# First pass of a graph network: paired one-hots and subtractions, and scatters with a bound

**Trace summary.** One profiled execution on the slowest core, in us unless ns is written; L12 is line 12 of the kernel. 1 busy time (PEld: TensorE's weight loads), 2 busy tenths in 40 slices (PEclk: granted clock), 3 DMA queues, 4 the chain that ended last, 5 costly groups with the idle time before them and its releaser, 6 DMA issues. The chain is left out here.

```text
span 9739.0 us, 220514 instructions
## 1 busy us (share of the span) xinstructions
PE 6999.0 (72%) x65965; PEld 5612.2 (58%) x65965; DVE 6984.0 (72%) x11424; ACT 4638.6 (48%) x13918; POOL 5214.0 (54%) x6131
## 2 busy tenths in 40 slices
PE   9777666776667666799666866685678766867777
PEld 8655444554545455699544744573456545766666
DVE  6544444444444577799877977797779577979997
ACT  0244444444444566644576057505750675069820
POOL 0255555555555455533465556564655455648864
PEclk9999555555555555555566976696669667955587
DMA  9455655555322588744577977796789578936686
GB/s 336 98 147 159 156 148 152 160 148 152 83 65 67 163 291 287 229 122 122 167 268 267 359 244 268 282 356 209 267 288 349 183 265 282 356 133 231 230 315 212
DMA packets 1102379, 2097.87 MB, mean 215 GB/s; under 512 B 392650, under 2 KB 570826, under 8 KB 1101610
## 3 DMA queue, kind: packets, MB, share of 16 engines
q1 hardware_dynamic: 774326, 1166.49, 40.6%
q0 software_dynamic: 224928, 663.45, 17.9%
q10 hardware_dynamic: 102612, 261.44, 8.1%
HBM read 1162.29 MB, written 928.60 MB: 215 GB/s over the span
## 5 line engine op out<-in xcount | busy, mean ns | idle before, releaser
L519 POOL DMA_INDIRECT messages_in_parts<-WORK,goal x1850 | 1994.5, 1078 | 1215.0 <-ACT WORK L704 702.5
L495 POOL DMA_INDIRECT edge_rows<-WORK x1664 | 1598.9, 961 | 1675.0 <-DVE WORK L1130 1188.9
L950 PE MATMUL psum<-BIG,WORK 128*128 x11840 | 1594.5, 305 | 898.8 <-ACT WORK L704 515.7
L1247 DVE TENSOR_TENSOR WORK<-WORK,psum 128x1024 bf16<-128x1024 uint8 x1480 | 1706.1, 1215 | 641.8 <-remote 572.2
L704 ACT CAST WORK<-psum 128x432 bf16<-128x432 f32 (+1 forms) x4440 | 1760.8, 553 | 625.1 <-remote 412.8
L950 PEld LDWEIGHTS psum<-BIG,WORK 128*128 128x128 bf16 x11840 | 1140.5, 131 | 1352.3 <-issue 903.0
L544 POOL TENSOR_TENSOR BIG<-BIG,WORK 128x48 f32 x2220 | 1195.0, 538 | 989.0 <-ACT WORK L720 390.5
L574 ACT ACTIVATE BIG<-psum,minus 128x128 f32<-128x128 f32 (+3 forms) x1664 | 876.6, 527 | 1462.4 <-remote 778.5
L1044 DVE TENSOR_TENSOR WORK<-lane_k,slot_part 128x1024 bf16<-128x1024 bf16 x2220 | 1549.2, 730 | 24.1 <-remote 13.5
L978 PE MATMUL psum<-WORK 128*128 128x144 bf16 x14800 | 1260.9, 236 | 328.7 <-DVE WORK L1044 271.4
L864 PE MATMUL psum<-WORK 99*128 99x128 bf16 (+3 forms) x1664 | 773.1, 465 | 865.9 <-ACT BIG L574 692.5
(11 more groups left out here) (183 smaller groups left out, 10338.6 us busy)
## 6 DMA issues: line engine op xcount, KB each, us to landing
WORK<-messages_in_parts SPq DMA_DIRECT2D x1850, 288.0 KB, 4.5
WORK<-parts_by_slot SPq DMA_DIRECT2D x444, 640.0 KB
messages_in_parts<-BIG ACTq DMA_DIRECT2D x37, 2880.0 KB
WORK<-blocks_by_edge SPq DMA_DIRECT2D x416, 256.0 KB
edge_rows<-BIG ACTq DMA_DIRECT2D x1, 76960.0 KB, 246.5
BIG<-edge_rows SPq DMA_DIRECT2D x74, 1040.0 KB
BIG<-whole_messages SPq DMA_DIRECT2D x370, 193.5 KB, 2.4
whole_messages<-BIG ACTq DMA_DIRECT2D x37, 1920.0 KB
```

Of the source, the lines that this page charges most:

```text
L495: pool.indirect_dma_start(rows_dram, bass.IndirectOffsetOnAxis(ap=at_stage[g][:, j:j + 1], axis=0), row_buf[g][:, j, :], None).then_inc(s_ ...
L519: pool.indirect_dma_start(unit_dram, bass.IndirectOffsetOnAxis(ap=goal[1 - d][:, t:t + 1], axis=0), msg[c].rearrange("p k f -> p (k f)"), ...
L950: m = pe.matmul(o, select[c % GB][:, k, :], V3[:, ds(b * W3, W3)], start=True, stop=True)
L1247: m = v.tensor_tensor(SEL[c % GB], part_of_batch, here_p.to_broadcast([128, T * K]), ALU.is_equal)
```

**Starting point.**

| | before |
|---|---|
| time, median of 3 runs | 9703.59 us (9676.33 to 9720.55) |
| time of the profiled execution | 9740.71 us |
| span of the profile | 9739.0 us |
| VectorE busy | 6984.0 us (72%) |
| TensorE busy | 6999.0 us (72%) |
| ScalarE busy | 4638.6 us (48%) |
| GpSimd busy | 5214.0 us (54%) |
| DMA, mean over the span | 215 GB/s, 2097.87 MB |
| first pass, select stage | about 3310 to 4075 us |
| first pass, sum stage | about 4079 to 4684 us |

**Computes.**

```python
m = relu(x[src] + edge_attr)                      # first pass: "edge"
x = layernorm(x + (1 + eps) * x + segment_sum(m, dst))
h = x                                             # two passes: "plain"
for _ in range(2):
    h = segment_sum(w[:, None] * h[dst], src)     # w = dinv[src] * dinv[dst]
x = layernorm(x + h)
h = relu(segment_sum(x[src], dst) @ w_rel1 + x @ w_root1 + b1)     # two "plain" passes
x = layernorm(x + segment_sum(h[src], dst) @ w_rel2 + h @ w_root2 + b2)
xw = x @ w                                        # last pass: "weight"
x = layernorm(x + relu(segment_sum(edge_weight[:, None] * xw[src], dst) + b))
```

**Patch.** In the sum stage of the first pass VectorE makes the one-hots, the rests and the low parts of two neighbouring batches by one instruction each, over operands with a further dimension of two, and all three have ten buffers, which lie in the same places of memory as five pairs. VectorE waits for both batches of a pair at once and signals two at the end. The matmuls read the new buffers. In all six select stages the indirect DMA is given a bound: rows whose place is past U - 1 are left out and no longer written.

```diff
@@ scratch memory @@
-        rest_w = [carve(128, [K * D]) for _ in range(GB)]
-        z_low = [carve(128, [K, D], BF16) for _ in range(GB)]
+        rest_at = used[0]
+        rest_w = [carve(128, [K * D]) for _ in range(RING)]
+        low_at = used[0]
+        z_low = [carve(128, [K, D], BF16) for _ in range(RING)]
+        z_middle = [upper(r) for r in rest_w]
+        used[0] = rest_at + GB * (K * D + K * D // 2)
...
+        onehot_pairs = [WORK[:, k * T * K:(k + 1) * T * K].bitcast(BF16).rearrange("p (a m k) -> p a m k", a=2, k=K)
+                        for k in range(GB)]
...
@@ scatters (GpSimd), select stages; the same edit for z_dram in the first pass @@
                         pool.indirect_dma_start(
                             unit_dram, bass.IndirectOffsetOnAxis(ap=goal[1 - d][:, t:t + 1], axis=0),
-                            msg[c].rearrange("p k f -> p (k f)"), None).then_inc(s_store[c], 16)
+                            msg[c].rearrange("p k f -> p (k f)"), None, bounds_check=U - 1, oob_is_err=False).then_inc(s_store[c], 16)
@@ sum stage of the first pass, TensorE @@
-                                for f, a in enumerate((z_high[c], z_middle[c % GB], z_low[c % GB])):
-                                    m = pe.matmul(bank[c % GB][:, 0:D], onehot[c % GB][:, :, k], a[:, k, :],
+                                for f, a in enumerate((z_high[c], z_middle[c], z_low[c])):
+                                    m = pe.matmul(bank[c % GB][:, 0:D], onehot_pairs[c // 2][:, c % 2, :, k], a[:, k, :],
@@ the same stage, VectorE @@
                 def take_rest(t):
 
-                    dve.wait_ge(s_relu, t + 1)
-                    wait_past(dve, s_sum, t + (q * BATCHES - (GB - 1)))
-                    v.tensor_tensor(rest[t % GB], z[t % RING], z_high[t % RING], ALU.subtract).then_inc(s_rest, 1)
+                    dve.wait_ge(s_relu, t + 2)
+                    wait_past(dve, s_sum, t + 2 - RING)
+                    k = t % RING // 2
+                    v.tensor_tensor(rest_pairs[k], z_pairs[k], z_high_pairs[k], ALU.subtract).then_inc(s_rest, 2)
+
+                def take_onehots(t):
+
+                    dve.wait_ge(s_mcopied, t + 2)
+                    wait_past(dve, s_sum, t + 2 - RING)
+                    v.tensor_tensor(onehot_pairs[t % RING // 2], lane_mk.unsqueeze(1).to_broadcast([P, 2, P, K]),
+                                    slot_part[d][:, t:t + 2, :].unsqueeze(2).to_broadcast([P, 2, P, K]), ALU.is_equal).then_inc(s_oh, 2)
 
                 def take_low(t):
 
-                    dve.wait_ge(s_rest, t + 1 + cut_before(q))
-                    v.tensor_tensor(z_low[t % GB], rest[t % GB], z_middle[t % GB], ALU.subtract).then_inc(s_low, 1)
...
+                    dve.wait_ge(s_rest, t + 2)
+                    k = t % RING // 2
+                    v.tensor_tensor(low_pairs[k], rest_pairs[k], middle_pairs[k], ALU.subtract).then_inc(s_low, 2)
+
+                if kind == "edge":
+                    for t in range(0, BATCHES + 2, 2):
+                        if t < BATCHES:
+                            take_rest(t)
+                        if t >= 2:
+                            take_onehots(t - 2)
+                        if t < BATCHES:
+                            take_low(t)
```

More of the change, by code:

```diff
@@ L214, in gnn_program @@
         used[0] = GB * T * K // 2 + 2 * GB * T * K // 4
-        rest_w = [carve(128, [K * D]) for _ in range(GB)]
-        z_low = [carve(128, [K, D], BF16) for _ in range(GB)]
+        rest_at = used[0]
[4 more added lines that the diff above has]
+        used[0] = rest_at + GB * (K * D + K * D // 2)
         shift = [carve(128, [GB, NBX]) for _ in range(4)]
         group_u8 = [carve(K * GB, [T], U8) for _ in range(2)]
-        rest = [r.rearrange("p (k f) -> p k f", f=D) for r in rest_w]
-        z_middle = [upper(r) for r in rest_w]
         select = [s.rearrange("p (k u) -> p k u", k=K) for s in SEL]
         onehot = [s.rearrange("p (m k) -> p m k", k=K) for s in SEL]
+        onehot_pairs = [WORK[:, k * T * K:(k + 1) * T * K].bitcast(BF16).rearrange("p (a m k) -> p a m k", a=2, k=K)
+                        for k in range(GB)]
+        rest_pairs = [WORK[:, rest_at + k * 2 * K * D:rest_at + (k + 1) * 2 * K * D] for k in range(GB)]
+        low_pairs = [WORK[:, low_at + k * K * D:low_at + (k + 1) * K * D].bitcast(BF16).rearrange("p (a n) -> p a n", a=2)
+                     for k in range(GB)]
+        z_pairs = [H[:, k * 2 * ZROW:(k + 1) * 2 * ZROW].rearrange("p (a n) -> p a n", a=2)[:, :, 0:K * D] for k in range(GB)]
+        z_high_pairs = [H[:, k * 2 * ZROW:(k + 1) * 2 * ZROW].bitcast(BF16).rearrange("p (a n h) -> p a n h", a=2, h=2)
+                        [:, :, 0:K * D, 1] for k in range(GB)]
+        middle_pairs = [r.bitcast(BF16).rearrange("p (a n h) -> p a n h", a=2, h=2)[:, :, :, 1] for r in rest_pairs]
+        rest_pairs = [r.rearrange("p (a n) -> p a n", a=2) for r in rest_pairs]
         z_row = [H[:, j * ZROW:(j + 1) * ZROW] for j in range(RING)]
@@ L528, in _ @@
                             z_dram, bass.IndirectOffsetOnAxis(ap=goal[1 - d][:, t:t + 1], axis=0),
-                            z_row[c].bitcast(I32), None).then_inc(s_store[c], 16)
+                            z_row[c].bitcast(I32), None, bounds_check=U - 1, oob_is_err=False).then_inc(s_store[c], 16)
                 if q == 0:
@@ L1316, in take_rest @@
                 def take_rest(t):
-                    dve.wait_ge(s_relu, t + 1)
-                    wait_past(dve, s_sum, t + (q * BATCHES - (GB - 1)))
-                    v.tensor_tensor(rest[t % GB], z[t % RING], z_high[t % RING], ALU.subtract).then_inc(s_rest, 1)
-                def take_low(t):
-                    dve.wait_ge(s_rest, t + 1 + cut_before(q))
-                    v.tensor_tensor(z_low[t % GB], rest[t % GB], z_middle[t % GB], ALU.subtract).then_inc(s_low, 1)
-                late = 1 if kind == "edge" else 0
@@ L1340, in _ @@
+                for t in range(BATCHES + 3 if kind != "edge" else 0):
+                    if t < BATCHES:
+                        wait_past(dve, s_sum, t + (q * BATCHES - (GB - 1)))
+                        equal(onehot[t % GB], lane_mk, slot_part[d][:, t, :]).then_inc(s_oh, 1)
+                    if t % 2 == 1 and 0 <= t - 3 < BATCHES:
                         reduce_pair(t - 3)
```

**Estimate beforehand.** VectorE's 1.63 us a batch bounded the first sum, then TensorE's 1.46. Gains of 55 there, 30 in the first scatter stage and 80 in four plain ones sum to 165 us: 9540 us predicted, range 9390 to 9680.

**Effect.** The edit cost 3.5% of the run time.

| | before | after |
|---|---|---|
| median (range, runs) | 9695.49 us (9670.98 to 9725.41, 10) | 10039.3 us (9988.68 to 10078.38, 10) |
| ratio after / before, 95% interval | | 1.0347 [1.0323, 1.0372] |
| span of the profiled execution | 9739.0 us | 9985.9 us |
| first pass, sum stage (first to last matmul) | 605 us | 882 us |
| first pass, select stage (first to last scatter) | 761 us | 752 us |

The kernel became slower by 344 us. The sum stage that was to gain lost 277 us, and the four plain select stages lost 61 together. The two profiles differ by 247 us only. Between the passes after's execution was quicker: from the last matmul of the fourth pass's sum to the first scatter of the fifth pass it took 55 us at a granted TensorE clock of 0.80, where before's took 82 us at 0.52, and the next such stretch and the end of the kernel were shorter by 28 and 27 us.

What follows compares the result with a forecast made beforehand.

Steps and rivals of the forecast that it cites:

- That VectorE set the pace of the first sum stage: First pass's sum: VectorE has no gap, 150.0 us busy of 150.0, one batch each 1.63 us.
- The prices of the paired instructions: First pass's sum: comparison of 2048 about 1150 ns, paired subtractions saving some 0.03 us each; VectorE 1.4 to 1.5 us.
- TensorE's 1.46: First pass's sum: 24 matmuls need 1.46 us a batch, which takes over from VectorE as the pace.
- That the stage's pace would be the work of its busiest engine: First pass's sum: 1.63 to about 1.48 us a batch, times 370 batches, 55 us gained.
- the 165 us forecast as gained: Whole kernel: 55 us in the first pass's sum, 30 and 80 in select stages, 165 us together.
- A third of the rows dropped: All six scatter stages: cells need 31,000 of 47,360 rows; a third are dropped, the last quarter of batches wholly.
- That less traffic would cut the waits: Select stages: less traffic cuts "remote" waits, 30 us in the first, 20 in each of four plain, none in the weighted.
- the 30 forecast: First select stage: 30 us gained from less scatter traffic.
- The bound makes the scatter longer: Scatters on GpSimd: 0.4 us more each would lose the five later passes 0.1 us a batch, 185 us.
- the way to the other side: Strongest case against: the bound lengthens every scatter, kernel ends near 9830 us; slower was given 0.05.
- the rival: Five later passes: longer scatters on GpSimd lose 185 us, kernel near 9830 us; slower was given 0.05.

**Why the prediction was wrong.**

The main cause of the 344 us is a ring of waits that the pairing closed in the sum stage of the first pass. ScalarE takes the sum of a batch four batches behind the one that it cuts at zero; an instruction of VectorE for batches t and t + 1 therefore waits for TensorE's sum of t - 4, and the one-hots that TensorE needs next stand behind it in VectorE's order. TensorE and VectorE then take turns, 4.8 us for two batches against 3.3. The stage went from 605 to 882 us. With ScalarE six batches behind instead, and nothing else changed, it took 565 us and the kernel 9721 instead of 10039; with ScalarE left as it was and VectorE's one-hots put ahead of the subtraction that waits, 583 us. And the kernel before, without pairs or bound, went from 605 to 702 us in this stage when ScalarE took its sums two batches behind. The remaining loss is in the select stages, 56 us in all; it came with the bound on one chip, and on a second it did not show.

- **That VectorE set the pace of the first sum stage, 1.63 us a batch,** was right: with the paired instructions and the ring opened it is still busy all of the time, now at 1.53 us.
- **The prices of the paired instructions** were mis-sized, a little: 1150 ns forecast for the one-hots of two batches, 1218 measured; VectorE 1.4 to 1.5 us a batch forecast, 1.53 measured; so TensorE's 1.46 never took over, and the pairs are worth 40 us, not 55. Summed by their durations VectorE's instructions went from 1.86 to 1.64 us a batch, but the overlap at their edges went from 0.24 to 0.12, since half as many instructions follow one another; 0.10 us were left. The Trainium skill ("VectorE: DVE Perf Modes", section "The TRN2 errata — SBUF-src ops pay a fixed extra latency per instruction") gives (N + 151) / 0.96 ns for a float32 tensor_tensor addition of N elements; from it I estimate 957 ns for 768 and 557 for 384. The traces of these subtractions agree for the pair that starts after a wait, 959, and nearly for the single one, 547; a pair directly behind another instruction shows 1037 to 1042. The same section says that one large tile pays the exposed latency once, where small ones pay it each; here part of it was already hidden, since three instructions of 1864 ns in sum passed in 1625.
- **That the stage's pace would be the work of its busiest engine (1.63 to about 1.48 us, times 370 batches, 55 us gained)**: this step failed. It took the busy engine's own work as the stage's new pace and did not ask whether its waits would still be met in time. A wait for two batches instead of one, a rest for two batches ahead of the one-hots, and the other engine's distance of four batches were all in the diff or the code. Added up along the ring, they give 4.8 us for two batches. The step missed by 277 + 55 = 332 us, of the 509 between the 165 us forecast as gained and the 344 lost.
- **A third of the rows dropped** was right: the scatters wrote 663.45 MB before and 446.16 after. The six select stages' share of the first is 619 MB (47,360 rows, of 1548 bytes in the first pass and 2304 in five), and 217 is 35% of it.
- **That less traffic would cut the waits, 110 us in five select stages**: this step failed too. In after the six select stages lost 56 us together (the first gained 9, the four plain ones lost 61, the weighted one 4), so the step missed by 166. The bound was put alone into the kernel before, once dropping the rows and once set so high that it drops none: the plain stages took 601 to 607 us with the dropping and 602 to 606 with all bytes written. The prediction read the waits for "remote" as transfers short of DMA bandwidth. Near the end of a plain select stage of after (5490 to 5590 us) the scatters' queue moves 0.49 MB, where it moved 18.58 in the like window before; the DMA engines are busy 0.26 at 84 GB/s, and 60 scatters pass in 100 us; before it was 0.76 at 265 GB/s, and 63. So fewer bytes bought nothing in these stages; what the waits for "remote" end by is open. Only the first select stage, whose DMA engines were the busiest (0.87), gained, 9 us of the 30 forecast, or 18 against the bound that drops nothing.
- **The bound makes the scatter longer**: named as the way to the other side, with 0.4 us each, and measured at 0.01 us and a move of 0.03. The kernel with the bound alone lost 58 us, and with a bound that drops nothing 84. The five later passes lost 59 us with the bound alone, by their select stages, where the rival had put 185; the total came out slower chiefly for another reason than the rival's. Nor does this price hold everywhere: on a second chip the plain stages took 605 to 611 us in a kernel without the bound and 601 to 605 in one with it.

These are the two windows that the point on traffic rests on, the first of after, the second of before (busy time of PE, PE's weight loads, DVE, ACT and POOL; then granted clock, DMA share, GB/s):

```profile
5490.00:5590.00 100.00, 64.11 (x480) 44.69 (x480) 69.35 (x60) 72.01 (x180) 57.79 (x60) 0.66 0.26 84
```

```profile
5220.00:5320.00 100.00, 67.25 (x506) 47.26 (x504) 72.72 (x64) 75.19 (x190) 60.42 (x63) 0.69 0.76 265
```

**What to carry to other kernels.**

When engines hand batches round by counted semaphores, write down for each engine how many batches behind or ahead each of its steps runs, and follow the ring once: its length in microseconds divided by the batches over which it closes must stay below the pace of the busiest engine. Here two batches in one instruction made the ring longer and closed it over two batches instead of four, and ten buffers for five did not help, since another engine's order still tied the steps; the remedy was one constant (four to six), or to put the work that the next engine needs ahead of the work that waits. A wait that ends "remote" beside busy DMA engines doesn't show that fewer bytes would end it sooner: here the DMA share fell from 0.76 to 0.26 and the pace did not rise. And a small price found on one chip (15 us a stage) is worth a look on a second before it is put down to the edit.

**What the runs showed of the hardware.**

- In the plain passes a scatter of 128 rows by GpSimd's indirect DMA has a median of 960 ns, and 972 with a bound, plus a move of 29 ns on its queue. The dropped rows still count as packets: 224928 with and without dropping, while the bytes fell by a third.
- Taking away 217 MB of 2098 did not shorten the plain select stages at all (590 to 593 us before, 605 to 610 after).
- The same stages without a bound took 585 to 593 us in two profiles and 605 to 611 in a third, on another chip, with scatters of 960 ns in each.
- Two instructions of VectorE that follow one another overlap at their edges: three of 1864 ns in sum pass in 1625. A subtraction of 768 float32 elements shows 959 ns after a wait and 1037 to 1042 directly behind another instruction.
- The float32 matmuls between the fourth and the fifth pass ran at a granted clock of 0.52, near the lower of its two levels (1.2 GHz), in one profile (82 us between the passes) and at 0.80 in another (55 us). In both TensorE had come out of a sum stage at 1.00, the upper level. Two profiles so differ by tens of microseconds where the edit did nothing; the medians, not the spans, give the size.
